# Two graph layers on one core: the transposes of y, K and S joined into one run, y in other PSUM banks, and half of values ahead of h2's transposes

## The edit

TensorE runs both halves of gram and the first half of adj_h first, then the transposes of y, K and S one behind the other. y's transposes write banks 0 and 1 (2 and 3 for the first element only). adj_h's second half waits for both relus, the transposes of K no longer do. The first half of values stands ahead of h2's transposes in every turn. ScalarE and VectorE take their work in an order to match.

```diff
-        Y_BANK = TL_BANK = [2, 3]
+        FIRST_Y_BANK = TL_BANK = [2, 3]
+        Y_BANK = [0, 1]
...
+        def y_bank(c, r):
+
+            return FIRST_Y_BANK[r] if c.n == 0 else Y_BANK[r]
...
                 half_gram(b, 0)
+                half_gram(b, 1)
+                if norm0:
+                    adj_h(a, (0, 1))
                 transpose_y(c)
-                half_gram(b, 1)
-                if norm0:
-                    adj_h(a, (0, 1))
-                if finish:
-                    pe.wait_ge(s.relu_done, RT * (c.n + 1))
+                if finish:
                     transpose_k(e)
                 turn_over(b)
                 if norm0:
+                    pe.wait_ge(s.relu_done, RT * (c.n + 1))
                     adj_h(a, (2, 3))
                 if finish:
                     pe.wait_ge(s.kt_lo_done, b.n)
                     mix(e, 0)
                     mix(e, 1)
-                else:
-                    values(b, 0)
-                if norm0:
-                    pe.wait_ge(s.gt_lo_done, FT * a.n + 2)
+                if norm0:
+                    pe.wait_ge(s.gt_lo_done, FT * (a.n + 1))
+                pe.wait_ge(s.relu_done, RT * (c.n + 1))
+                values(b, 0)
                 transpose_h2(c)
-                if norm0:
-                    pe.wait_ge(s.gt_lo_done, FT * (a.n + 1))
-                if finish:
-                    values(b, 0)
+                if finish:
                     pe.wait_ge(s.added, RT * b.n)
                 values(b, 1)
...
                 copy_s(b, 0)
-                relu_y(c)
                 copy_s(b, 1)
+                if norm0:
+                    high_gt(a, 0, 2)
+                relu_y(c, (0,))
                 if finish:
                     high_kt(e)
-                if norm0:
-                    high_gt(a, 0, 2)
+                relu_y(c, (1,))
                 if norm0:
                     high_gt(a, 2, FT)
                 normalised(c, xt[c.x], (h2, s.h2_done), 1, s.shift2)
+                high_v(b, 0)
                 high_h2t(c)
-                high_v(b, 0)
...
-                residual(c)
+                if norm0:
+                    low_gt(a, 0, 2)
+                residual(c, (0,))
+                if finish:
+                    low_kt(e)
+                residual(c, (1,))
                 statistics2(c)
-                if finish:
-                    low_kt(e)
-                aggregate2(c)
-                if norm0:
-                    low_gt(a, 0, 2)
-                minus_mean_rstd(c, 1, s.rstd2, s.shift2)
                 if norm0:
                     low_gt(a, 2, FT)
                     top_q(a)
+                aggregate2(c)
                 norms_of(b)
+                minus_mean_rstd(c, 1, s.rstd2, s.shift2)
                 if finish:
                     add_result(e, 0)
                     add_result(e, 1)
+                low_v(b, 0)
                 low_h2t(c)
-                low_v(b, 0)
```

More of the change, by code:

```diff
@@ L360, in transpose_y @@
                     for m in range(FT):
-                        last = nc.tensor.transpose(bank[Y_BANK[r]][:, m * P:(m + 1) * P],
+                        last = nc.tensor.transpose(bank[y_bank(c, r)][:, m * P:(m + 1) * P],
                                                    yt[:, m, r * P:(r + 1) * P], ident[:, :])
@@ L534, in turn @@
                 half_gram(b, 0)
-                transpose_y(c)
                 half_gram(b, 1)
@@ L538, in turn @@
                     adj_h(a, (0, 1))
+                transpose_y(c)
                 if finish:
-                    pe.wait_ge(s.relu_done, RT * (c.n + 1))
                     transpose_k(e)
@@ L548, in turn @@
                     mix(e, 1)
-                else:
-                    values(b, 0)
-                if norm0:
-                    pe.wait_ge(s.gt_lo_done, FT * a.n + 2)
-                transpose_h2(c)
                 if norm0:
                     pe.wait_ge(s.gt_lo_done, FT * (a.n + 1))
+                pe.wait_ge(s.relu_done, RT * (c.n + 1))
+                values(b, 0)
+                transpose_h2(c)
                 if finish:
-                    values(b, 0)
                     pe.wait_ge(s.added, RT * b.n)
@@ L658, in scale_y, with relu_y @@
                                      scale=rinv_col[:, m:m + 1]).then_inc(s.yt_scaled, 1)
-            def relu_y(c):
-                for r in range(RT):
+            def relu_y(c, tiles=range(RT)):
+                for r in tiles:
                     act.wait_ge(s.y_done, RT * c.n + r + 1)
-                    nc.scalar.activation(yn[:, r, :], bank[Y_BANK[r]][:, :], ACT.Relu,
+                    nc.scalar.activation(yn[:, r, :], bank[y_bank(c, r)][:, :], ACT.Relu,
                                          bias=bm_col[:, r:r + 1]).then_inc(s.relu_done, 1)
@@ L929, in invert_sum, with residual @@
                 nc.vector.reciprocal(rinv_col[:, m:m + 1], bank[YT_BANK[m]][:, C:C + 1]).then_inc(s.rinv_done, 1)
-            def residual(c):
-                for r in range(RT):
+            def residual(c, tiles=range(RT)):
+                for r in tiles:
                     dve.wait_ge(s.relu_done, RT * c.n + r + 1)
@@ L1191, in turn @@
                     combine(e)
-                residual(c)
-                statistics2(c)
+                if norm0:
+                    low_gt(a, 0, 2)
+                residual(c, (0,))
                 if finish:
                     low_kt(e)
-                aggregate2(c)
-                if norm0:
-                    low_gt(a, 0, 2)
-                minus_mean_rstd(c, 1, s.rstd2, s.shift2)
+                residual(c, (1,))
+                statistics2(c)
                 if norm0:
```

## The computation

```python
def layer0(x, wq, wk, wm, bm):                 # wm is adj
    q = einsum('c,bcn->bn', wq, x); k = einsum('c,bcn->bn', wk, x)
    scores = leaky_relu(q[:, None, :] + k[:, :, None], 0.01)
    att = softmax(scores, axis=-1)
    agg = einsum('bcn,bmn->bcm', x, att)
    return relu(einsum('oc,bcm->bom', wm, agg) + bm[None, :, None])

def layer1(h, causal_mask, W_lang, W_grav, W_V, W_O, gate_logit, log_sigma):   # the mask is adj
    z_l, z_g, v = h @ W_lang.T, h @ W_grav.T, h @ W_V.T
    A_l = maximum(zn @ zn.T, 0) * not_eye      # zn: rows of z_l over their norms
    A_g = exp(-d2 / (2 * sigma * sigma)) * not_eye     # d2: distances of the rows of z_g
    K = w_l * row_stochastic(A_l * mask) + (1 - w_l) * row_stochastic(A_g * mask)
    return (K @ v) @ W_O.T

h = maximum(_layernorm(x), 0.0); x = x + layer0(h, ...)
h = maximum(_layernorm(x), 0.0); x = x + layer1(h, ...)
```

## The kernel as it stood

| what | before |
| --- | --- |
| time, median of three | 1091.76 us |
| profiled execution: its own time, its span | 1092.56 us, 1090.8 us |
| TensorE (PE) busy | 1080.7 us, 99% |
| VectorE (DVE) busy | 871.6 us, 80% |
| ScalarE (ACT) busy | 616.1 us, 56% |
| GpSimd (POOL) busy | 80.2 us, 7% |
| mean granted TensorE clock | 0.998 of full |

### Its profile

One profiled execution on the slowest core, in us unless ns is written; L12 is line 12 of the kernel. 1 busy time (PEld: TensorE's weight loads), 2 busy tenths in 40 slices (PEclk: granted clock), 3 DMA queues, 4 the chain that ended last, 5 costly groups with the idle time before them and its releaser, 6 DMA issues. The chain is left out here.

```text
span 1090.8 us, 19301 instructions
## 1 busy us (share of the span) xinstructions
PE 1080.7 (99%) x7167; PEld 981.3 (90%) x7167; DVE 871.6 (80%) x2639; ACT 616.1 (56%) x1183; POOL 80.2 (7%) x139
## 2 busy tenths in 40 slices
PE   8999999999999999999999999999999999999998
PEld 6989999999999999999999999999999999999986
DVE  6768887778887778887778887778887778887765
ACT  5556565655655656655656655556655555655541
POOL 1000000000000000000000000000000000000000
PEclk9999999999999999999999999999999999999999
DMA  6110122220122220112221121220121221022101
GB/s 231 33 23 9 53 61 62 61 62 14 49 61 62 62 61 15 48 61 62 61 61 19 44 61 62 61 62 18 44 62 62 61 61 29 33 62 61 42 30 40
DMA packets 38700, 57.95 MB, mean 53 GB/s; under 512 B 11728, under 2 KB 12240, under 8 KB 38608
## 3 DMA queue, kind: packets, MB, share of 16 engines
q1 hardware_dynamic: 38608, 56.72, 18.1%
HBM read 39.78 MB, written 16.92 MB: 52 GB/s over the span
## 5 line engine op out<-in xcount | busy, mean ns | idle before, releaser
L351 PE MATMUL bank<-gt_hi,pw_hi 128*128 128x258 f32 x512 | 145.4, 284 | 1.9 <-DVE pw_lo L860 1.9
L353 PE MATMUL bank<-gt_hi,pw_lo 128*128 128x258 f32 x512 | 144.7, 283 | 0.0
L352 PE MATMUL bank<-gt_lo,pw_hi 128*128 128x258 f32 x512 | 144.5, 282 | 0.0
L860 DVE TENSOR_TENSOR v_lo<-bank,v_hi 128x512 fp32r<-128x512 f32 x64 | 44.1, 690 | 88.3 <-ACT v_hi L668 88.3
L668 ACT CAST v_hi<-bank 128x512 fp32r<-128x512 f32 x64 | 37.5, 587 | 135.0 <-PE bank L330 135.0
L860 DVE TENSOR_TENSOR t_lo<-bank,t_hi 128x512 fp32r<-128x512 f32 x128 | 85.2, 686 | 32.3 <-ACT t_hi L668 32.2
L328 PE MATMUL bank<-m_hi,h2t_hi 128*128 128x512 f32 x256 | 104.3, 407 | 0.0
L812 POOL TENSOR_TENSOR rstd<-var_eps,minus_half 128x2 f32<-128x2 f32 x64 | 49.1, 768 | 736.1 <-DVE var_eps L873 736.1
L328 PE MATMUL gram<-t_hi,h2t_hi 128*128 128x512 f32 x256 | 102.5, 400 | 0.0
L330 PE MATMUL bank<-m_hi,h2t_lo 128*128 128x512 f32 x256 | 101.1, 395 | 0.0
L329 PE MATMUL bank<-m_lo,h2t_hi 128*128 128x512 f32 x256 | 100.9, 394 | 0.0
(11 more groups left out here) (200 smaller groups left out, 3073.2 us busy)
## 6 DMA issues: line engine op xcount, KB each, us to landing
xt<-in_x SPq DMA_DIRECT2D x32, 512.0 KB, 6.5
out_x<-result SPq DMA_DIRECT2D x31, 512.0 KB, 5.7
k_rows<-k_scratch SPq DMA_DIRECT2D x31, 320.0 KB, 3.7
stage_b<-norm_scratch SPq DMA_DIRECT2D x31, 256.0 KB, 4.7
stage_a<-in_wl SPq DMA_DIRECT2D x4, 256.0 KB, 4.8
stage_b<-in_wg SPq DMA_DIRECT2D x1, 1024.0 KB, 8.5
yn<-in_wo_t SPq DMA_DIRECT2D x2, 256.0 KB, 7.9
xt<-in_wv SPq DMA_DIRECT2D x1, 512.0 KB, 9.1
```

The costliest lines, as they stand in the source:

```text
L351: nc.tensor.matmul(dst, pw_hi[:, j, ms], gt_hi[:, j, :], start=(j == 0), stop=False)
L352: nc.tensor.matmul(dst, pw_hi[:, j, ms], gt_lo[:, j, :], start=False, stop=False)
L353: last = nc.tensor.matmul(dst, pw_lo[:, j, ms], gt_hi[:, j, :], start=False, stop=(j == FT - 1))
L860: nc.vector.tensor_tensor(dst, src, f(hi), ALU.subtract).then_inc(done, 1)
```

## Timing with the edit

Run time went up by 1.8%.

| what | before | after |
| --- | --- | --- |
| time, median of four | 1091.82 us (1091.3 to 1092.32) | 1111.29 us (1111.1 to 1111.63) |
| ratio, 95% interval | | 1.0176 (1.0164 to 1.0188) |
| span of the profiled execution | 1090.8 us | 1109.7 us |
| TensorE (PE) busy | 1080.7 us | 1086.8 us |
| mean granted TensorE clock | 0.998 | 1.0 |

The change costs 19.5 us, 1.8%. The list of waits of the kernel after names it: in total us, times, longest us. PEld is TensorE's weight load, which has to wait before its product can.

A forecast was written before the change was run, and what follows sets the result against it. TensorE, busy for 99% of the span, was taken to bound the kernel, so any wait costs in full. 1091.8 + 17.4 - 2.5 = 1106.7, leaned upward to 1107.5 us; range 1101 to 1114 us.

The forecast's parts named there:

- The main cause: Before adj_h's second half, TensorE waits for the second relu, behind ScalarE's copy of K: 17.4 us over 29 turns.
- The size of the wait: At adj_h's second half: 0.52 to 0.55 us plus some 0.05 to 0.1 for signal and restart, 0.6 us a turn.
- the saving of 2.5 us from joining the transposes: Where TensorE goes from transposes of y to products: one switch fewer saves some 0.08 us in each of 31 turns.
- The rest stays hidden: K's low part, h2's chain and the split of h2's transposes stay covered by other work, adding no time.
- leaned upward for smaller waits: Over the whole kernel: a slight addition for smaller waits, from the sum of 1106.7 to 1107.5 us.

## Afterwards

### Why the prediction was right, and which of its terms was not

The change made the kernel 19.5 us slower, 1111.3 us, because TensorE waits 0.63 us in each of 29 turns for a relu on ScalarE. The measured time lies in the predicted range of 1101 to 1114 us, on its upper side (1107.5 was forecast). The prediction said: TensorE never idles, so a wait costs in full; adj_h's second half now waits for both relus because y moved into its banks; the second relu sits behind the copy of K on ScalarE; this gives 0.6 us in 29 turns, 17.4 us. Joining the transposes of y to those of K and S was to save 2.5 us, and everything else was to stay hidden.

**The main cause was right, and is shown.** TensorE waits 0.63 us in each of 29 turns and 0.3 us in the first, 18.5 us in all, for the second relu. With the second relu put ahead of the copy of K, and nothing else altered, the kernel took 1093.48 us instead of 1111.29. With ScalarE's order kept and the banks of adj_h's last two tiles swapped, so that the tile which comes first needs only the relu that is done first, it took 1091.84 us. With the run of transposes put ahead of adj_h's first half, which then covers the wait, it took 1092.96 us. The wait is made of three things together: the shared bank, the place of the relu behind a copy whose own input comes later, and a tile order that asks for the late bank first. The Trainium skill ("PSUM — Partial Sum Buffer", section "PSUM bank collisions raise a hardware error") advises guarding PSUM by semaphores per bank and 32-partition quadrant, or simply per bank, and not per address. The wait here is a guard by bank, and the 18.5 us are what it costs when the release is late; no run here shows what happens without it.

**The size of the wait was nearly right.** From the rows of before the second relu would end 1.75 to 1.78 us after K's transposes start, with TensorE ready at 1.23. After the change it ended at 1.81 (502.01 to 503.82), and TensorE went on 0.05 us later. The forecast of 0.6 us stands against 0.63; the first turn added 0.3 us, so the waits came to 18.5 us where 17.4 were forecast.

**The step that failed is the saving of 2.5 us from joining the transposes.** The prediction took the 0.48 us of the first product behind a run, against 0.40 for the next, as a price of leaving the run. It is the rest of the transposes' own time. Eight transposes of y took 0.87 us from their start to the start of more transposes, and 0.79 to the start of a product; that product's successor then came 0.32 us on instead of 0.23. 0.79 + 0.09 = 0.88: the same. With the run placed behind a 512-column product instead of a 258-column one it was 0.88 again. A transpose costs 0.11 us in a long run and in a short one (K's four took 0.43 both before and after), so leaving a run costs next to nothing that a join could save.

How little shows with the wait taken away by the swap of banks. From the first product of gram to the product behind S's transposes TensorE runs the same instructions in both orders: 9.033 us before, 9.015 joined (means over 28 turns). So the join is worth some 0.02 us a turn, 0.5 us in all, and not 0.08. The usual turn gains 0.04 us, 32.59 to 32.60 against 32.63, which is 1.2 us in 29 turns. The other 0.02 lies behind the join, mostly in values and h2's transposes (6.48 us before, 6.46 after), and its cause is open.

The Trainium skill ("TensorE: Matmul & The Clock Gate", section "LDWEIGHTS (loading the stationary operand)") puts a load of 128 columns at 128 / 1.2, some 107 ns. The 0.109 us from one transpose to the next is close to that; the trace lists each of their loads with 0.140 us, which is not. That the load is what sets the pace was not tested.

**"The rest stays hidden" missed the first turn.** There it has no mix between adj_h and values. Values used to go on at once, since its first half has a bank of its own in that turn; after the change it waits until VectorE has split adj_h's last tile. TensorE's row, from the timeline of the kernel after:

```profile
75.41 0.50 PE L333 MATMUL bank<-m_hi,h2t_hi 128*128 128x512 f32 x1 [1.16 <-DVE gt_lo L903]
```

The first turn grew by 1.82 us; the wait is 1.4 us by the weight load ahead of this product, 1.16 by the product itself. With only values moved in the kernel before, it grew by 1.02 us. So the two small terms nearly cancel: 1.2 us saved in the usual turns, 1.7 us more in the first, and the kernel with the banks swapped ends where the old one was, at a ratio of 1.0001 (0.9993 to 1.001).

The three misses (the waits 1.1 us too short, the saving 1.3 us too large, and 1.5 us left out in the first turn beside its wait for the relu) all lie on one side. The forecast landed in its range because each is small beside the 18.5 us, not because they cancelled. The 0.8 us by which it leaned upward for smaller waits had no row behind it.

The books of the two profiled executions, 18.9 us apart: first product of gram 0.7 us later (not traced), first turn 1.8 us, 29 turns of 0.626 us 18.15 us, together 20.7; the rest, from the last turn's first product of gram to the end, is 1.8 us shorter after. Most of that is no work of the change: TensorE was granted only half its clock for some three of the last microseconds of the profiled execution before. Its stretches, with PE busy (instructions), granted clock, DMA share and GB/s:

```profile
1082.00:1083.00 1.00, 0.22 (x1) 1.00 0.00 0
1083.00:1084.00 1.00, 1.00 (x4) 0.54 0.00 0
1084.00:1085.00 1.00, 1.00 (x4) 0.50 0.00 0
```

From the first to the last of the final twelve products it took 4.17 us there (1082.78 to 1086.95) and 2.64 us after (1103.20 to 1105.84), a difference of 1.5 us. Runs of the kernel before differ by as much: of 35 in a later set, 13 with a mean granted clock of 0.998 took 1092.44 to 1093.79 us, and 18 with 1.0 had a median of 1091.23.

Two repaired kernels differ by 1.6 us: 1093.48 with the second relu put ahead of the copy of K, 1091.84 with the banks swapped. In the profiled executions 1.2 us of it lie in six turns of the first kernel, of 32.7 to 33.1 us, in three pairs. Each pair follows one of the three longest waits of VectorE for the rows of k that a DMA brings (1.3 to 1.6 us; with the banks swapped the longest is 0.6). The longest of these turns, VectorE and then TensorE's weighted sum for y:

```profile
963.76 0.38 DVE L911 TENSOR_REDUCE q_max<-k_rows 128x1 f32<-128x128 f32 x1 [1.63 <-DMA k_rows<-k_scratch]
970.52 0.36 PE L356 MATMUL bank<-gt_hi,pw_hi 128*128 128x258 f32 x1 [0.24 <-DVE pw_lo L862]
```

That the late rows cause these turns fits the order of events and was not tested; why they come later is open.

### What to carry to other kernels

When an operand moves to another buffer, look up who writes that buffer next and what stands between the last reader and its release on the reader's own queue: here a relu whose input was ready stood behind a copy whose input was not, and each turn paid 0.63 us. Such a wait can be cut by order on the reader, or, as cheaply, by letting the writer take the buffers in the order in which they come free. On a pipelined engine read a saving from the distance between starts over the whole run, not from the length of one instruction: what looks like the price of a switch may be the tail of the work before it. And price the first turn apart, since it lacks the work that hides a wait in the others.

### What the runs showed of the hardware beyond that

A float32 transpose of 128 x 128 on TensorE lists 0.27 us and repeats every 0.109 us, both behind a product of 512 columns and behind one of 258. The Trainium skill ("TensorE: Matmul & The Clock Gate", section "Part 4: PE-mode transpose") gives about 275 ns for the length of a bf16 one in a kernel's context, close to the 272 ns that this trace gives for a float32 one.

TensorE's clock stayed at its upper level, 2.4 GHz, through 29 waits of 0.6 us a turn apart: the granted clock after is 1.0 over the span. It fell to 0.50, the 1.2 GHz level, in the profiled execution before, at the kernel's end, behind a wait of 0.96 us for the low part of the last K. In the profiled execution after, the same wait stood at the same place, and the clock did not fall. So the wait alone does not decide it; what does is open.
